# Last layer's context attention: query weights folded into the keys, heads packed densely, folding placed inside the token attention; expert loops written out

**Profile.** The page is one execution under the profiler, slowest core; times in us unless marked ns, Lnnn a source line. Parts: engine busy times, 40 slices in busy tenths (PEclk is TensorE's granted clock), DMA queues, the critical chain, the costliest instruction groups (busy, mean ns, idle before and its releaser), DMA issues. The chain is left out here.

```text
span 2598.3 us, 40989 instructions
## 1 busy us (share of the span) xinstructions
PE 2209.0 (85%) x13502; PEld 1578.9 (61%) x13502; DVE 1790.4 (69%) x3875; ACT 1240.5 (48%) x2573; POOL 1207.8 (46%) x1417
## 2 busy tenths in 40 slices
PE   6999668573999975759999999999999765899698
PEld 3666456462888853545666666666666454699555
DVE  5778657545788855656877776777667546477598
ACT  6887445212566642225544444444444332344365
POOL 5330037001799920137766766766656000022298
PEclk8999779765999998769999999999999887799699
DMA  1000033001666600012344343334333300000174
GB/s 46 3 2 3 9 88 75 6 1 33 140 153 153 150 4 18 1 64 61 86 102 85 89 99 86 94 74 102 91 74 76 73 6 1 33 1 2 36 172 100
DMA packets 62976, 161.83 MB, mean 62 GB/s; under 512 B 7563, under 2 KB 18571, under 8 KB 55000
## 3 DMA queue, kind: packets, MB, share of 16 engines
q1 hardware_dynamic: 62792, 159.50, 26.9%
HBM read 156.46 MB, written 3.01 MB: 61 GB/s over the span
## 5 line engine op out<-in xcount | busy, mean ns | idle before, releaser
L1988 PE MATMUL bank<-l2h_og,l2h_wo 128*128 128x512 f32 x512 | 260.5, 593 | 1.8 <-DVE LNT L2248 1.6
L2098 ACT ACTIVATE l2h_pr<-twin,l2h_nmx 128x512 f32<-128x512 f32 x256 | 176.1, 688 | 153.0 <-PE bank L1977 106.6
L1077 POOL TENSOR_TENSOR l1m_hid_lo<-l1m_hid,l1m_hid_hi 128x512 fp32r<-128x512 f32 x136 | 217.2, 1617 | 62.1 <-ACT l1m_hid_hi L1056 61.5
L2090 ACT ACTIVATE l2h_prT<-bank 128x512 f32<-128x512 f32 x256 | 151.7, 593 | 195.4 <-PE bank L1977 195.4
L2251 DVE TENSOR_REDUCE l2h_nmx<-twin 128x2 f32<-128x1024 f32 x128 | 156.1, 1220 | 92.7 <-PE twin L1966 92.6
L2322 POOL TENSOR_TENSOR l2h_vs<-l2h_vg 128x256 f32<-128x256 f32 x256 | 192.7, 753 | 20.7 <-DVE l2h_vg L2224 20.7
L2224 DVE TENSOR_TENSOR l2h_vg<-bank,l2h_gv 128x512 f32<-128x512 f32 x256 | 174.8, 683 | 34.7 <-POOL l2h_vs L2322 21.7
L2236 DVE TENSOR_TENSOR l2h_og<-bank,l2h_gt 128x512 f32<-128x512 f32 x256 | 173.0, 679 | 5.1 <-PE bank L1988 2.7
L2317 POOL TENSOR_TENSOR l2h_plain<-l2h_plain,l2h_rotated 128x512 f32<-128x512 f32 x64 | 82.5, 1288 | 173.1 <-DVE l2h_rotated L2217 173.1
L1977 PE MATMUL bank<-ident,l2h_pr 128*128 128x128 f32 x1024 | 161.0, 280 | 0.0
L1977 PEld LDWEIGHTS bank<-ident,l2h_pr 128*128 128x128 f32 x1024 | 117.1, 141 | 67.1 <-issue 43.0
(11 more groups left out here) (638 smaller groups left out, 6278.0 us busy)
## 6 DMA issues: line engine op xcount, KB each, us to landing
l2h_gt<-l2m_gate_rows SPq DMA_DIRECT2D x128, 512.0 KB, 7.5
l1m_c<-l1m_weights SPq DMA_DIRECT2D x64, 512.0 KB, 6.3
l3m_c<-l3m_weights SPq DMA_DIRECT2D x32, 512.0 KB, 6.4
l0m_c<-l0m_weights SPq DMA_DIRECT2D x16, 512.0 KB, 6.8
l1m_w<-in_l1m_pairs SPq DMA_DIRECT2D x32, 192.0 KB, 6.2
l2h_fresh<-in_l2m_wqkv SPq DMA_DIRECT2D x8, 768.0 KB, 4.9
l2h_wo<-in_l2m_wo SPq DMA_DIRECT2D x8, 512.0 KB, 3.7
l0m_w<-in_l0m_pairs SPq DMA_DIRECT2D x8, 192.0 KB, 4.8
```

Source lines behind the costliest of these rows:

```text
L1077: nc.gpsimd.tensor_tensor(hid_lo[:, at, :], hid[:, (n + PRE) % 4, :], hid_hi[:, at, :], ALU.subtract)\
L1988: nc.tensor.matmul(ybank[:, :], wo[s][:, e, :], og[:, e % 4, :], start=(e == 0), stop=(e == E - 1))\
L2090: nc.scalar.activation(prT[:, j // 2 % 2, h, :, j % 2 * P:(j % 2 + 1) * P], tbank[:, :].rearrange("p (c q) -> p c q", c=TPB), ACT.Copy).th ...
L2098: nc.scalar.activation(pr[:, h, :], sbank[:, h, :], ACT.Exp, bias=nmx[:, k % 2, h:h + 1], accum_out=rs[:, g % 2, t, h:h + 1]).then_inc(exp ...
```

**Timings so far.**

- median of 3 runs: 2604.85 us (2599.19 to 2605.13)
- profiled execution, its own time / its span: 2600.05 us / 2598.3 us
- busy over the span: PE, DVE, ACT, POOL: 85%, 69%, 48%, 46%
- granted TensorE clock, mean: 0.902
- context attention, 2260 to 2400 us: PE / DVE / ACT / POOL busy in 2280:2300: 20.00 / 13.08 / 9.12 / 5.17 of 20 us, clock 1.00
- its preparation, 2246 to 2252 us: PE 5.47 of 6 us, clock 0.50
- token attention's projections, 2132 to 2138 us: PE 6.00 of 6 us, clock 1.00
- token attention's rounds, 2160 to 2180 us: PE 14.95, DVE 12.84, ACT 4.46 of 20 us, clock 0.80
- expert block of layer 1: one gap of 1.29 us on POOL in each turn of some 24.5 us
- expert block of layer 3, 2500 to 2600 us: POOL 86.79, DVE 84.94, PE 82.72 of 100 us

**Task.**

```python
h = layernorm(x)                                  # 4 x 512 x 128
q, k, v = h @ w_q, ctx @ w_k, ctx @ w_v           # 1024 columns each, 16 heads of 64
p = softmax(q_head @ k_head.T / sqrt(64))         # per head: 512 x 77
x = x + concat(p @ v_head) @ w_o                  # w_o 1024 x 128
```

**Modification.** The folding computes, for each head, (w_q of the head) times (its keys) once per batch, so that scores are one product of the normalized tokens with 16 x 77 = 1232 columns. Values times output weights are computed for all heads, laid out over the same 1232 columns, and turned into ten pieces of up to 128 rows. This work (60 items on TensorE, each with a copy by ScalarE, through banks 6 and 7) is dealt out over the projections and the four rounds of the token attention, whose output moves to bank 4. Its weight loads are issued in the token attention's norm. The new context stage takes one whole tile at a time: scores in three banks (6, 5 and 5 heads), one exponential, one sum and one scaling over 1232 columns, ten transposes, ten value products. The hardware loops of the expert function become written-out code.

```diff
-        def steps(engine, step):
+        def steps(step):
             for n in range(-PRE, DLAG):
                 step(0, n, False)
-            with engine.Fori(0, TURNS - 1) as it:
+            for it in range(TURNS - 1):
                 for n in range(DLAG, DLAG + PER):
                     step(it, n, False)
...
+CHUNKS, PARTS = 10, 32
+def folding(F):
+    items = [("keys", g, 0) for g in range(8)] + [("keys_in", g, r) for g in range(8) for r in range(2)]
+    items += [("values", g, 0) for g in range(8)] + [("values_out", g, r) for g in range(8) for r in range(2)]
+    items += [("turn", b, c) for b in range(B) for c in range(0, CHUNKS, 4)]
...
# token attention, TensorE: one item
+                def fold(n):
+                    kind, a, c = folded[n]
+                    bank = T.bank[6 + n % 2]
+                    if n == 0:
+                        pe.wait_ge(F.loaded, 16 * len(F.loads))
+                    if n >= 2:
+                        pe.wait_ge(moved, n - 1)
+                    if kind == "keys" or kind == "values":
+                        out = nc.tensor.matmul(bank[:, 0:B * L], (F.wk if kind == "keys" else F.wv)[:, a, :], T.CTXT[:, :],
+                                               start=True, stop=True)
+                    elif kind == "keys_in" or kind == "values_out":
+                        rows = slice(c * 64, (c + 1) * 64)
+                        w_, m_ = (F.wqT, F.k) if kind == "keys_in" else (F.wo, F.v)
+                        pe.wait_ge(moved, F.ready[n] + 1)
+                        out = nc.tensor.matmul(bank[:, 0:B * L], w_[rows, a, :], m_[rows, a, :], start=True, stop=True)
+                    else:
...
# the projections
                         last.then_inc(projected, 1)
+                        if n >= 4:
+                            fold_some(n - 4)
...
# the rounds
                     if t + 1 < TPB:
                         scores(t + 1)
+                    for part in range(8 + 6 * t, 14 + 6 * t):
+                        fold_some(part)
                     pe.wait_ge(normal, t + 1)
+                    if t:
+                        pe.wait_ge(added, t)
...
-                    if t >= 2:
-                        pe.wait_ge(added, t - 1)
...
# token attention, ScalarE: after each projection from the fifth, and after each round's exponential
+                    for part in range(8 + 6 * t, 14 + 6 * t):
+                        keep_some(part)
...
+def l3_context(nc, T, A, F):
+    GROUPS = ((0, 6), (6, 5), (11, 5))
+    SLAG, TLAG, VLAG, ALAG, RING = 1, 3, 4, 5, 4
...
# TensorE
+                for i in range(NT + VLAG):
+                    if i < NT:
+                        for e, (h, n) in enumerate(GROUPS):
+                            if i:
+                                pe.wait_ge(centred, 3 * (i - 1) + e + 1)
+                            nc.tensor.matmul(sbank[e][:, 0:n * L], T.LNT[:, i * P:(i + 1) * P],
+                                             F.kp[:, i // TPB, h * L:(h + n) * L], start=True, stop=True).then_inc(scored, 1)
+                    j = i - TLAG
+                    if 0 <= j < NT:
+                        pe.wait_ge(normal, j + 1)
...
+                    j = i - VLAG
+                    if j >= 0:
...
+                        for c in range(CHUNKS):
+                            if c % 4 == 0:
+                                pe.wait_ge(copied, 3 * j + c // 4 + 1)
+                            wide = min(P, HL - c * P)
+                            last = nc.tensor.matmul(obank[j % 2][:, 0:D], prT[0:wide, j % 2, c, :], F.vo[0:wide, j // TPB, c, :],
+                                                    start=(c == 0), stop=(c == CHUNKS - 1))
...
# VectorE
+                for i in range(NT + ALAG):
+                    if i < NT:
...
+                        for e, (h, n) in enumerate(GROUPS):
+                            dve.wait_ge(scored, 3 * i + e + 1)
+                            z = heads(sbank[e][:, 0:n * L])
+                            link(nc.vector.tensor_reduce(mx[:, e, 0:n], z, axis=AX, op=ALU.max))
+                            nc.vector.tensor_tensor(heads(pr[:, i % RING, h * L:(h + n) * L]), z, spread(mx[:, e, 0:n], L),
+                                                    ALU.subtract).then_inc(centred, 1)
+                    j = i - SLAG
+                    if 0 <= j < NT:
+                        dve.wait_ge(expd, j + 1)
...
+                        link(nc.vector.tensor_reduce(rs[:, j % 2, :], heads(pr[:, j % RING, :]), axis=AX, op=ALU.add))
+                        nc.vector.reciprocal(rs[:, j % 2, :], rs[:, j % 2, :]).then_inc(summed, 1)
+                    j = i - ALAG
+                    if j >= 0:
+                        dve.wait_ge(pv_done, j + 1)
+                        x = T.X[:, j, :]
+                        nc.vector.tensor_tensor(x, x, obank[j % 2][:, 0:D], ALU.add).then_inc(added, 1)
```

More of the change, by code:

```diff
@@ L16 @@
 from concourse import mybir
-STAGES = tuple(range(12))
+STAGES = tuple(range(11))
 B, S, D = 4, 512, 128
@@ L55, in chain, with layernorm @@
     return link
-def layernorm(nc, T, src, dst, dstT, loads=(), load_sem=None, gain=None, shift=None, eps=1e-5, zeros=()):
+def layernorm(nc, T, src, dst, dstT, loads=(), load_sem=None, more=(), more_sem=None, gain=None, shift=None, eps=1e-5, zeros=()):
     n = T.ln_calls
@@ L70, in _ @@
                 sp.dma_start(to, frm).then_inc(load_sem, 16)
+            for to, frm in more:
+                sp.dma_start(to, frm).then_inc(more_sem, 16)
         @block.gpsimd
@@ L845, in fetch @@
         def fetch(sp, s, turn):
-            sp.dma_start(wslot[s][:, :], A[f"{name}_pairs"][bass.ds(turn * SLOTS + s, 1), :, :]
+            sp.dma_start(wslot[s][:, :], A[f"{name}_pairs"][turn * SLOTS + s:turn * SLOTS + s + 1, :, :]
                          .rearrange("a p c -> (a p) c")).then_inc(arrived[s], 16)
@@ L989, in fetch_cw @@
                         sp.dma_start(cslot[s][e * I:(e + 1) * I, :],
-                                     weights[bass.ds(turn * 2 * SLOTS + 2 * s + e, 1), :].broadcast_to([I, N]))\
+                                     weights[turn * 2 * SLOTS + 2 * s + e:turn * 2 * SLOTS + 2 * s + e + 1, :].broadcast_to([I, N]))\
                             .then_inc(cw_here[s], 16)
@@ L993, in _ @@
                     fetch_cw(s, 0)
-                with sp.Fori(0, TURNS - 1) as it:
+                for it in range(TURNS - 1):
                     for s in range(SLOTS):
@@ L1030, in step @@
                                 m + PRE < BLK, False, k - DLAG + 1).then_inc(down_done, 1)
-                steps(pe, step)
+                steps(step)
                 for blk in range(BLK):
@@ L1062, in step @@
                         nc.scalar.activation(w_hi[s][:, :], wslot[s][:, :], ACT.Copy).then_inc(w_high[s], 1)
-                steps(act, step)
+                steps(step)
                 for c in range(B):
@@ L1089, in step @@
                                 .then_inc(w_low[s], 1)
-                steps(pool, step)
+                steps(step)
             @block.vector
@@ L1117, in step @@
                         .then_inc(hidden, 1)
-                steps(dve, step)
+                steps(step)
                 for c in range(B):
@@ L1624, in _, with l3_attention @@
                 add_output(B - 1)
-def l3_attention(nc, T, A):
+CHUNKS, PARTS = 10, 32
[3 more added lines that the diff above has]
+    items += [("turn", b, c) for b in range(B) for c in range(0, CHUNKS, 4)]
+    place = {item: n for n, item in enumerate(items)}
+    needs = {"keys_in": lambda a, c: ("keys", a, 0), "values_out": lambda a, c: ("values", a, 0),
+             "turn": lambda a, c: ("values_out", 7, 1)}
+    F.ready = [place[needs[kind](a, c)] if kind in needs else None for kind, a, c in items]
+    return items
+def l3_attention(nc, T, A, F):
     EPS = 1e-9
@@ L1648, in l3_attention @@
         loads = [(w[:, :], A["l3a_w"]), (tril[:, :, :], A["tril"])]
-        layernorm(nc, T, T.X[:, :, :], T.LNX[:, :, :], T.LNT[:, :], loads, loaded)
+        made, moved = st.sem("made"), st.sem("moved")
+        folded = folding(F)
+        layernorm(nc, T, T.X[:, :, :], T.LNX[:, :, :], T.LNT[:, :], loads, loaded, more=F.loads, more_sem=F.loaded)
         with nc.Block() as block:
@@ L1652, in _, with fold_some @@
             def _(pe):
+                def fold(n):
[14 more added lines that the diff above has]
+                    else:
+                        pe.wait_ge(moved, F.ready[n] + 1)
+                        for e in range(c, min(c + 4, CHUNKS)):
+                            wide = min(P, F.HL - e * P)
+                            out = nc.tensor.transpose(bank[0:wide, (e - c) * P:(e - c + 1) * P],
+                                                      F.vt[:, a, e * P:e * P + wide], T.ident[:, :])
+                    out.then_inc(made, 1)
+                def fold_some(part):
+                    for n in range(len(folded) * part // PARTS, len(folded) * (part + 1) // PARTS):
```

(137 more changed lines are left out.)

**After the run.** The edit saved 3.0% of the run time.

The changed kernel takes 2524.95 us (median of 4 runs, 2516.67 to 2529.61), the kernel before beside it 2604.82 (2599.19 to 2605.13): a ratio of 0.9695 with a 95% interval of 0.9666 to 0.9723, some 80 us less. The profiled executions took 2529.61 and 2600.05 us, 70.4 us apart (by their spans, 2527.8 and 2598.3, 70.5).

A forecast was written before the change was run, and what follows sets the result against it. TensorE was taken to bound the last layer's context attention before, with TensorE and VectorE near balance after. Stage gain 80, less 20 for folding, plus 5 for loops gave 65 us less: 2540 us, range 2515 to 2566.

The forecast's parts named there:

- 5.6 us of TensorE a tile after, VectorE near balance: New context attention of the last layer: TensorE takes 5.6 us a tile, VectorE 5.8 with gaps, the two near balance.
- A gain of 80 us in the stage: Last layer's context attention, end of layer norm to last add: 111 us instead of 190.6, a gain of 80.
- filling and draining: New context attention loop: 12 us on top of 93 us for sixteen tiles.
- a cold clock: Start of the new context attention: 6 us lost to a cold clock.
- 0.4 us of gaps: VectorE in the new context attention: 5.4 us of work a tile becomes 5.8 with gaps.
- 20 us for the folding: Token attention of the last layer: folding products and transposes moved there cost 20 us, 9 in projections and 11 in rounds.
- 9 predicted: Token attention's projections, TensorE busy throughout: fifteen folding items at 0.57 us each cost 9 us.
- 11 predicted: Token attention's four rounds: about 11 folding items in each, partly hidden in ScalarE's waits, charged 11 us in all.
- the 0.8 to 1.2 supposed: Folding items in the token attention's rounds: 0.8 to 1.2 us each, as two banks go back and forth with ScalarE.
- 5 us for the written-out expert loops: Expert function: writing out loops may remove layer 1's 1.3 us gap a turn, 9 us at most; 5 taken.
- The rival, a low clock through the new loop: New context loop: waits keep TensorE at its lower clock, 11.2 us a tile, stage 191 us, kernel 2625; slower given 0.04.

**Why the kernel is faster, and where the prediction was right and wrong.**

**The main cause.** The last layer's context attention is bounded by TensorE before, and after the change again once its pipeline is full, and the change takes TensorE work out of it: the stage shrank from 201.7 to 108.6 us between norms, 93.1 less. The clock isn't the cause: the mean granted clock of the stage was 0.93 before and 0.94 after. The gain has three parts:

- 41.2 us: the projections of queries, keys and values that were dealt out inside the loop. With them alone left out, the old kernel's stage fell to 160.5 us and the kernel from 2600.0 to 2559.5.
- 29.4 us: ten transposes and ten value products a tile instead of sixteen each. With the sixteen issued again the new stage took 137.9 us, the tile 7.39 us instead of 5.40, and the kernel 2557.5 instead of 2525.0.
- 22.6 us, the difference between these two runs (160.5 and 137.9), whose tiles take TensorE about the same, 7.43 and 7.39 us. It is the preparation in front of the loop: from the end of the norm to the first maximum it took 27.2 us with the old stage and 1.6 with the new one. From the first maximum to the last add the new one took 3.4 us more (125.2 against 121.8), as its steps are four times as large; the last 0.4 us lie between the last add and the next norm. No run changes the preparation alone.

Against it stands the folding, which replaces the projections: 17.5 us in the token attention (97.2 to 114.7). In a block of its own it took 41.3 us. The gain of the kernel in the two traces is thus 93.1 - 17.5 = 75.6 us, less 5.0 us that the changed kernel's profiled run lost in untouched stages; the medians are 80 apart. The 4 us over 75.6 are within what executions of one kernel differ by; beside the later runs the kernel before had a median of 2600 us.

**5.6 us of TensorE a tile after, VectorE near balance: right, but the wrong one was taken for the slower.** The prediction gave TensorE 5.6 us a tile and VectorE 5.8 with gaps, and reckoned with the 5.8. TensorE took 5.40 us and VectorE 5.23, and the tiles stand 5.40 apart. That TensorE sets this pace was tried: with VectorE's maxima left out (1.65 us a tile less) the steady pace stayed 5.40 and VectorE waited 1.84 us a tile for TensorE instead of 0.19. TensorE's costs a piece were right too: a transpose of 128 columns takes 0.11 us and a float32 product of 128 columns 0.22. The Trainium skill, in "FP8 and Floating Point Precision", section "TensorE Precision Notes", has true float32 as four passes through the array; by that, 128 columns would take 4 x 128 / 2.4 GHz = 0.21 us as an estimate, and the trace agrees with 2.23 us for ten.

**A gain of 80 us in the stage: right in kind, 13 us too small.** The prediction took 5.8 us for each of 16 tiles, 12 for filling and draining and 6 for a cold clock, 111 in all; from the end of the norm to the last add it was 97.5. Two terms were mis-sized, by about as much each.

The first is the tile, 6.4 us in sixteen. VectorE's durations were forecast at 5.4 us and add up to 5.35, but the 0.4 us of gaps on top weren't there: where an instruction needn't wait, it starts some 0.1 us before the recorded end of the one ahead of it (2255.60 with 0.56 us, the next at 2256.07). So VectorE needed 5.23 us, TensorE's 5.40 set the pace, and sixteen tiles are 86.4 us rather than 93.

The second is the cold clock, 6 us, which cost 0.9 at most. In the changed kernel the granted clock was still 0.50 until 2254.8 us, and the first maximum came 2.51 us after the norm; in the run with sixteen products, at a clock of 1.00 from the norm's end on, it came after 1.64. Later the granted clock was 0.72 between 2263 and 2269 us, but TensorE had little but scores to do while the pipeline filled, and VectorE held its 4.91 us a tile. The run with the hardware loops back had no such fall and took the same 95.0 us from the first maximum to the last add. Filling and draining took the other 11.1 us (97.5 - 86.4), where 12 were forecast.

**20 us for the folding: right, 17.5 in this trace.** The split was right as well. The projections grew by 6.9 us (9 predicted) and the rounds by 10.6 (11 predicted). From the first instruction of a round on VectorE to that of the next, the first round went from 8.96 to 16.98 us, the others changed by -0.3, +0.9 and +2.0: the items fit into the waits of the later rounds, and the first had only 5 us of them. Part of the price is the clock of that execution: the first round took 16.98 us at a granted clock of 0.70, but 14.57 at 0.88 with the maxima left out and 12.94 at 1.00 with sixteen products, edits that leave this stage alone, and in those runs the folding cost 13.3 and 12.1 us instead of 17.5. In a separate block, at a clock of 0.96, an item took 0.69 us, against the 0.8 to 1.2 supposed.

**5 us for the written-out expert loops: wrong, it was nothing.** With the hardware loops put back the kernel took 2526.6 us, and layer 1's stretch 273.7 us with them and 274.0 without. What failed is the reading behind this term, which is also in the table of the profile before: the gap of 1.29 us on GpSimd was taken for a turn's end. The gap is still there after the change:

```profile
702.76 1.74 POOL L1079 TENSOR_TENSOR l1m_hid_lo<-l1m_hid,l1m_hid_hi 128x512 fp32r<-128x512 f32 x1 [1.29 <-ACT l1m_hid_hi L1058]
...
727.11 1.73 POOL L1079 TENSOR_TENSOR l1m_hid_lo<-l1m_hid,l1m_hid_hi 128x512 fp32r<-128x512 f32 x1 [1.30 <-ACT l1m_hid_hi L1058]
...
743.56 1.74 POOL L1079 TENSOR_TENSOR l1m_hid_lo<-l1m_hid,l1m_hid_hi 128x512 fp32r<-128x512 f32 x1 [1.29 <-ACT l1m_hid_hi L1058]
```

It comes after 24.4 us and then after 16.5 us, 12 and 8 steps, while a turn has 16. TensorE issues nine products of 0.227 us a step (2.04 us), is busy in 272.8 of the stretch's 274.0 us and sets the pace. GpSimd needs 7.3 to 7.8 us for the four low halves and one weight split of four steps, which take TensorE 8.16; it falls idle once the difference has added up, and the gap costs nothing. In the kernel before the gaps stand 24.5 us apart too (705.97 and 730.45), 12 steps; counting them would have shown it. The Trainium skill, in "Advanced Engine Details and Errata", section "Control Flow Timing", gives about 108 ns for a compare-and-branch; no run here isolates one.

**The rival, a low clock through the new loop (2625 us): didn't come.** The granted clock was 0.89 from 2253 to 2277 us and 1.00 from 2277 to 2325. Once transposes and products had joined the scores, TensorE had no waits left: it was busy in all 48 us from 2277 to 2325.

**The sum.** 80 - 20 + 5 = 65 us, 2540, with a range of 2515 to 2566; the median was 2525. The loops' term was too large by 5, the folding's by 2.5 and the stage's gain too small by 13: the terms as measured make 75.6 us, 11 more than the sum. That the loops' 5 us hid part of the stage's error was luck, and the range was wide enough for the rest.

**What to carry to other kernels.**

In a stage that one engine bounds, count that engine's instructions per unit of output: here folding a weight into the small operand removed the per-batch projections, and packing 77-row pieces to 128 cut transposes and products from 16 to 10, of which every one showed up (6 x 0.11 + 6 x 0.22 = 2.0 us a tile, and the tile took 1.99 more with them). Preparation of a later stage is cheap in a stage that waits on another engine's chain, but it costs where a round's wait is shorter than its share of it: read the wait of each round, not their total. Before charging a gap to a loop's end, count the steps between two gaps and compare them with the steps of a turn.

**What the runs showed of the hardware.**

- VectorE instructions without a wait between them overlap in the records: a subtraction of 385 columns lasts 0.56 us and the next maximum starts 0.47 after it (2255.60 and 2256.07). Where the next one waits for the result, they don't: that maximum lasts 0.55 us and its subtraction starts 0.59 after it (2256.66). The Trainium skill, in "VectorE: DVE Perf Modes", section "The DRAIN you can't avoid", says that a next instruction that isn't held starts earlier than the end of the flush; the trace agrees in kind, by about 0.1 us.
- Untouched stages have two lengths, and the clock goes with them. From the last low half of layer 1 to the token attention's norm it took 1193.0 us in the kernel before and in the changed one and 1193.2 with the loops back, with TensorE granted its lower level for 161 us of it; but 1184.5 with sixteen products and 1182.8 without maxima, with 143 and 141 us at the lower level. What picks one of the two wasn't tried.
- In the rounds of the token attention the same code took 80.7 us from the first ScalarE copy of scores to the next norm at a granted clock of 0.76, 1.00, 0.91 and 0.72 in four stretches, and 75.2 us in the run with sixteen products, at 1.00, 1.00, 1.00 and 0.72:

```profile
2159.00:2180.00 21.00, 16.91 (x69) 10.78 (x68) 8.51 (x19) 7.96 (x22) 0.00 (x0) 0.76 0.00 1
...
2197.00:2216.00 19.00, 17.00 (x82) 10.71 (x80) 12.78 (x13) 7.59 (x17) 0.00 (x0) 0.91 0.00 0
```

```profile
2149.00:2170.00 21.00, 16.72 (x86) 11.50 (x85) 11.33 (x22) 9.34 (x22) 0.00 (x0) 1.00 0.00 1
...
2185.00:2202.00 17.00, 13.95 (x78) 9.06 (x76) 12.94 (x13) 6.88 (x17) 0.00 (x0) 1.00 0.00 0
```

These are the windows of the changed kernel and of the one with sixteen products: stretch and its length, busy time of PE, PEld, DVE, ACT and POOL with their instructions, clock, DMA share and GB/s. The code of this stage is the same in both, so of the folding's 17.5 us some 5 go with the clock granted in that run; no run sets the clock by itself.
